# Moving the gating product of a state-space stage from VectorE to GpSimd

## Chip, cores and metric

The kernel runs on one core of a Trainium2 chip. The metric is the device time of one execution of the whole program, in microseconds (us). The program is a stack of eight blocks; the change touches the first of them alone, a bidirectional state-space (Mamba) layer.

## What is computed

The reference adds eight blocks to a residual stream of 32 sequences of 256 tokens, 128 channels each. The first block runs this layer once forward and once on the reversed sequence, each with weights of its own, and adds both results to the stream:

```python
def _mamba(x, ...):                       # D_INNER 256, D_STATE 16, DT_RANK 8
    xc, z = jnp.split(x @ in_w.T, 2, axis=-1)
    xc = silu(causal_depthwise_conv(xc, taps=4) + conv_b)
    dt, Bm, Cm = split(xc @ xp_w.T)       # 8, 16 and 16 columns
    delta = softplus(dt @ dtp_w.T + dtp_b)
    A = -jnp.exp(A_log)
    def step(h, inp):
        u_t, d_t, B_t, C_t = inp
        h = jnp.exp(d_t[..., None] * A) * h + (d_t * u_t)[..., None] * B_t[:, None, :]
        return h, jnp.sum(h * C_t[:, None, :], axis=-1)
    y = scan(step) + xc * Dskip
    y = y * silu(z)                       # the gating product
    return y @ out_w.T
```

The line `y * silu(z)` is what the change moves.

## The kernel before

Channels lie on the partitions, tokens along the free axis. A **unit** q is a tile of 512 tokens in one direction; there are 32 units (16 tiles, two directions), and the 256 inner channels make two halves of 128. Each unit has 16 **steps** n, one for each of the 16 states. The five engines run programs of their own, each a loop over q and n in a fixed order written out by hand, and meet only at counted semaphores. An engine that waits holds up everything behind it in its own program.

What each engine does for a step n of unit q:

- GpSimd (POOL) computes `drive(n)` (L396): `du` times a broadcast row of B, 128x1024, into one of 8 buffers `bu`. It may write a buffer only when the sum of the step 8 before has been taken from it (`summed`).
- ScalarE (ACT) computes `decay(n)` (L599): two exponentials, one for each half, into three PSUM banks `dA`; each waits for the scan three halves earlier.
- VectorE (DVE) runs `scan(n)` (L667), two scans of 512 that read `dA` and overwrite `bu`, and then `weigh(n-1)` (L673), the product with the broadcast row of C. For n = 2 and 7 that product is on GpSimd (L405).
- TensorE (PE) runs `spread_c(n)` (L475), which broadcasts the row of C into PSUM and must come after `weigh(n-1)`, and `reduce(n-4)` (L490), which adds the weighed states to the two banks `ysum`. The reduce of step n is four steps late: `reduce` of step 15 falls into step 3 of the next unit, and step 4 starts the next sum with the skip term (L484), after the old sum has been read.

Into these steps is woven the front of the next unit, on a few of the steps. TensorE: the convolution (L442) in steps 0 to 3, `project_u` (L458) in 5, `project_dt` (L465) in 7 and 8, the gate's projection (L450) in 11 and 12, and the output product `out` (L498, L499) of the unit before in step 6. ScalarE: `take_gate` (L554), `take_conv` (L548) in 3 and 5, the silus of the next unit's `u` (L558) and of this unit's `z` (L562) in step 6 between two loads of the activation table, `take_xdbl` (L568, L569) in 9, `take_pre` (L578) in 10 and 11, `round_rest` (L573) in 10, the softplus (L582 to L591) in 11 to 13, and the copy of the output product into the stream (L604) in step 10. GpSimd: `split_rest` (L356) after `drive(11)`, `split_last` (L365) after `drive(14)`, and `step_size` (L375, L381), which makes the next unit's `delta` and `du`, after `drive(15)`.

The gating product of unit q-1 is VectorE's, after `scan(4)` and `weigh(3)` of unit q. It waits for the last reduce of unit q-1 and writes `du` of that unit over:

```python
            def gated(q):
                dve.wait_ge(summed, NST * (q + 1) + LEAD)
                dve.wait_ge(z_ready, q + 1 + LEAD)
                nc.vector.tensor_tensor(du[:, q % 2, :, :], ysum, z[:, q % 2, :, :], ALU.mult).then_inc(y_ready, 1)
```

Two PSUM banks, `work`, pass between TensorE and ScalarE in the order that `front` lists; a use may begin when the use before the last has been read.

Of the kernel before, what the change touches and what calls it, by code (L numbers as in the profile page):

```python
# [10 lines left out]
ALU = mybir.AluOpType  # L11
# [9 lines left out]
LEAD = 64  # L21

NST = 16
# [222 lines left out]
def mamba(nc, mem, X, U):  # L246
# [10 lines left out]
    LATE = 3  # L257
    DECAYS = 3
    POOLED_C = (2, 7)
    b_rows = mem.scratch["b_rows"]  # L260
    with ExitStack() as ctx:
        def sb(name, shape, dt=F32):
# [18 lines left out]
        ysum = mem.psum[:, 6:8, :]  # L281

        (xpad_ready, work_ready, work_read, u_ready, z_ready, first_ready, rest_ready, second_ready, parts_ready, c_ready, soft_step, soft_ready, delta_ready, du_ready, bu_ready, dA_ready, scanned,
         weighed_vector, weighed_pool, summed, y_ready, zeroed, bc_stored) = ctx.enter_context(signals(
            nc, "mamba", "xpad", "work", "work_read", "u", "z", "first", "rest", "second", "parts", "c_bc", "soft_step", "soft", "delta", "du", "bu", "dA", "scanned",
            "weighed_vector", "weighed_pool", "summed", "y", "zeroed", "bc_stored"))
        b_landed = ctx.enter_context(signals(nc, "mamba_b_landed", *"0123"))
        c_landed = ctx.enter_context(signals(nc, "mamba_c_landed", *"01"))
        block = ctx.enter_context(nc.Block())
# [2 lines left out]


        def front(q):
            return [("conv", q, 0), ("conv", q, 1), ("xdbl", q, 0), ("out", q - 2, 0), ("dt", q, 0), ("dt", q, 1), ("gate", q, 0), ("gate", q, 1)]

        order = [use for q in range(UNITS + 2) for use in front(q) if 0 <= use[1] < UNITS]
        position = {use: i for i, use in enumerate(order)}
# [48 lines left out]
        @block.gpsimd  # L347
        def _(pool):
            nc.gpsimd.memset(xpad[:, :, :, :], 0.0).then_inc(zeroed, 1)

            def split_rest(q):
                pool.wait_ge(first_ready, q + 1 + LEAD)
                pool.sem_inc(PASSED[0], 1)
                pool.wait_ge(work_read, position["xdbl", q, 0] + 1 + LEAD)
                pool.sem_inc(PASSED[0], 1)
                nc.gpsimd.tensor_tensor(rest[:, :], xdbl[:, :], first[:, :], ALU.subtract).then_inc(rest_ready, 1)  # L356

            def split_last(q):
                pool.wait_ge(second_ready, q + 1 + LEAD)
                pool.sem_inc(PASSED[0], 1)  # L360
                pool.wait_ge(rest_ready, q + 1 + LEAD)
                pool.sem_inc(PASSED[0], 1)
                pool.wait_ge(c_ready, C_UNIT * (q - 1) + LEAD)
                pool.sem_inc(PASSED[0], 1)
                nc.gpsimd.tensor_tensor(parts[:, q % 2, :], rest[:, :], second[:, :], ALU.subtract).then_inc(parts_ready, 1)  # L365

            def step_size(q):
                d = q % 2
                pool.wait_ge(soft_ready, q + 1 + LEAD)
                pool.sem_inc(PASSED[0], 1)  # L370
                pool.wait_ge(soft_step, 3 * q + 3 + LEAD)
                pool.sem_inc(PASSED[0], 1)
                pool.wait_ge(dA_ready, 2 * NST * (q - 1) + LEAD)
                pool.sem_inc(PASSED[0], 1)
                nc.gpsimd.tensor_tensor(delta[:, d, :, :], pre[:, :, :], soft[:, :, :], ALU.add).then_inc(delta_ready, 1)  # L375
                if q >= 2:
                    pool.wait_ge(work_ready, position["out", q - 2, 0] + 1 + LEAD)
                    pool.sem_inc(PASSED[0], 1)
                pool.wait_ge(delta_ready, q + 1 + LEAD)
                pool.sem_inc(PASSED[0], 1)  # L380
                nc.gpsimd.tensor_tensor(du[:, d, :, :], delta[:, d, :, :], u[:, d, :, :], ALU.mult).then_inc(du_ready, 1)  # L381

            def drive(q, n):
                J = NST * q + n
                if n == 0:
                    pool.wait_ge(du_ready, q + 1 + LEAD)
                    pool.sem_inc(PASSED[0], 1)
                if n % CHUNK == 0:
                    chunk = J // CHUNK
                    pool.wait_ge(b_landed[chunk % SLOTS], 16 * (chunk // SLOTS + 1) + LEAD)  # L390
                    pool.sem_inc(PASSED[0], 1)
                pool.wait_ge(summed, J - BU + 1 + LEAD)
                pool.sem_inc(PASSED[0], 1)
                slot, row = place(J)
                b = b_all[:, slot, row, :].unsqueeze(1).to_broadcast([D, 2, T])
                nc.gpsimd.tensor_tensor(bu[:, J % BU, :, :], du[:, q % 2, :, :], b, ALU.mult).then_inc(bu_ready, 1)  # L396

            def weigh(J):
                pool.wait_ge(scanned, 2 * J + 2 + LEAD)
                pool.sem_inc(PASSED[0], 1)  # L400
                q, n = J // NST, J % NST
                pool.wait_ge(c_landed[q % 2], 16 * (q // 2 + 1) + LEAD)
                pool.sem_inc(PASSED[0], 1)
                c = c_rows[:, q % 2, POOLED_C.index(n), :].unsqueeze(1).to_broadcast([D, 2, T])
                nc.gpsimd.tensor_tensor(bu[:, J % BU, :, :], bu[:, J % BU, :, :], c, ALU.mult).then_inc(weighed_pool, 1)  # L405

            split_rest(0)
            split_last(0)
            step_size(0)
            for q in range(UNITS):  # L410
                more = q + 1 < UNITS
                for n in range(NST):
                    J = NST * q + n
                    drive(q, n)
                    if n == 11 and more:
                        split_rest(q + 1)
                    if n == 14 and more:
                        split_last(q + 1)
                    if J >= LATE and by_pool(J - LATE):
                        weigh(J - LATE)  # L420
                    if n == 15 and more:
                        step_size(q + 1)
            for J in range(NST * UNITS - LATE, NST * UNITS):
                if by_pool(J):
                    weigh(J)

        @block.tensor
        def _(pe):
# [49 lines left out]
            def reduce(J):  # L478
                q, n = J // NST, J % NST
                d = q % 2  # L480
                if n == 0:
                    pe.wait_ge(y_ready, q + LEAD)
                    for h in range(HALVES):
                        nc.tensor.matmul(ysum[:, h, :], mem.skip[:, d, h, :], u[:, d, h, :], start=True, stop=False, skip_group_check=True)  # L484
                if by_pool(J):
                    pe.wait_ge(weighed_pool, pool_until[J + 1] + LEAD)
                else:
                    pe.wait_ge(weighed_vector, vector_until[J + 1] + LEAD)
                for h in range(HALVES):
                    last = nc.tensor.matmul(ysum[:, h, :], mem.ident, bu[:, J % BU, h, :], start=False, stop=(n == NST - 1),  # L490
                                            skip_group_check=True)
                last.then_inc(summed, 1)
# [16 lines left out]
            for q in range(UNITS):  # L509
                more = q + 1 < UNITS  # L510
                for n in range(NST):
# [3 lines left out]
                    if more:  # L515
                        if n < 4:
                            convolve(q + 1, n // 2, n % 2)
                        if n == 5:
                            project_u(q + 1)
                    if n == 6 and q >= 1:  # L520
                        out(q - 1)
                    if more:
                        if n in (7, 8):
                            project_dt(q + 1, n - 7)
                        if n in (11, 12):
                            project_gate(q + 1, n - 11)
            for J in range(NST * UNITS - LATE - 1, NST * UNITS):
# [4 lines left out]
        def _(act):  # L532
# [55 lines left out]
            def softplus_ln(q):  # L588
                act.wait_ge(soft_step, 3 * q + 2 + LEAD)
                nc.scalar.activation(soft[:, :, :], soft[:, :, :], ACT.Ln, bias=mem.one, scale=1.0).then_inc(soft_step, 1)  # L590
                nc.scalar.activation(pre[:, :, :], pre[:, :, :], ACT.Relu).then_inc(soft_ready, 1)  # L591

            def decay(q, n):
                if n == 0:
                    act.wait_ge(delta_ready, q + 1 + LEAD)
# [27 lines left out]
            for q in range(UNITS):  # L623
                more = q + 1 < UNITS
                for n in range(NST):
# [2 lines left out]
                        take_gate(q, 1)  # L628
                    if more and n in (3, 5):
                        take_conv(q + 1, int(n > 3))  # L630
                    if n == 6:
                        if more:
                            silu_u(q + 1)
                        silu_z(q)
                        nc.scalar.preload_act_table_set(LN_AND_EXP)
                    if n == 10 and q >= 1:
                        out(q - 1)
                    if more:
                        if n == 9:
# [11 lines left out]
                        if n == 15:  # L651
                            take_gate(q + 1, 0)
                            if q + 2 < UNITS:
                                load(q + 2)
            out(UNITS - 1)

        @block.vector
        def _(dve):
# [13 lines left out]
                dve.wait_ge(scanned, 2 * J + 2 + LEAD)  # L672
                nc.vector.tensor_tensor(bu[:, J % BU, :, :], bu[:, J % BU, :, :], c_bc.unsqueeze(1).to_broadcast([D, 2, T]), ALU.mult).then_inc(weighed_vector, 1)  # L673

            def gated(q):
                dve.wait_ge(summed, NST * (q + 1) + LEAD)
                dve.wait_ge(z_ready, q + 1 + LEAD)
                nc.vector.tensor_tensor(du[:, q % 2, :, :], ysum, z[:, q % 2, :, :], ALU.mult).then_inc(y_ready, 1)

            dve.wait_ge(zeroed, 2 + LEAD)  # L680
            for q in range(UNITS):
                for n in range(NST):
                    J = NST * q + n
                    scan(J)
                    if J >= 1 and not by_pool(J - 1):
                        weigh(J - 1)
                    if n == LATE + 1 and q >= 1:
                        gated(q - 1)
            weigh(NST * UNITS - 1)
            gated(UNITS - 1)  # L690

# [2721 lines left out]
```

## Time and profile before

| | us |
|---|---|
| median of 3 executions | 5727.92 (5727.39 to 5729.35) |
| span of the profiled execution | 5727.6 |
| state-space stage, first scan to last copy into the stream | 118.8 to 1884.4 |
| one unit, from one gating product to the next | 54.76 |

The profiled execution's span, from its first to its last instruction, is 0.3 us under the median of the timed ones, so sums made against the profile can be read against the median as they are. Times in rows are us from the start of the span. Units repeat: the same row stands about 54.7 us later in the next one.

### The profile page before, as it was taken

How to read it: one execution, taken by the hardware profiler on the slowest of the kernel's cores; microseconds unless marked ns; L12 is line 12 of the kernel's file. 1: busy time of each engine (PE TensorE's matmuls, PEld its weight loads, DVE VectorE, ACT ScalarE, POOL GpSimd, SP SyncE). 2: the span in 40 equal slices, each digit the busy share in tenths (PEclk: the TensorE clock that was granted, in tenths of full speed). 3: DMA queues.
4: the chain of work that ended last, by engine and by line, in shares of the span. 5: the costliest groups of instructions: out<-in, count | busy, mean ns of one | idle time of the engine just before them, and what ended most of it. 6: DMA issues, size and time to landing. Idle time of an engine off the chain costs nothing. (4 is left out here: it accounts for less than half of the span.)

```text
span 5727.6 us, 82016 instructions
## 1 busy us (share of the span) xinstructions
PE 4806.0 (84%) x23949; PEld 2649.0 (46%) x24066; DVE 4213.8 (74%) x6527; ACT 3084.3 (54%) x5279; POOL 3258.7 (57%) x2343
## 2 busy tenths in 40 slices
PE   5898888988888788997877999984997799884997
PEld 1333333333333343444433555542885355542886
DVE  5999999999999386034755888864885566664885
ACT  5666666666666355234644777851331577751331
POOL 3889889898898163113623444445343555546333
PEclk8999999999999899999988999987997899987998
DMA  2233333322222000200001333302664343412565
GB/s 84 86 116 124 135 127 120 135 101 90 82 93 75 7 0 0 90 0 0 0 8 43 94 93 87 86 22 76 193 194 146 85 97 97 99 27 78 181 195 182
DMA packets 209606, 508.01 MB, mean 89 GB/s; under 512 B 32592, under 2 KB 57552, under 8 KB 197840
## 3 DMA queue, kind: packets, MB, share of 16 engines
q1 hardware_dynamic: 190096, 464.92, 26.3%
q0 software_dynamic: 18176, 37.79, 1.8%
q8 instruction: 178, 2.92, 0.2%
q14 instruction: 196, 1.61, 0.1%
q10 hardware_dynamic: 960, 0.79, 0.1%
HBM read 381.73 MB, written 121.63 MB: 88 GB/s over the span
## 5 line engine op out<-in xcount | busy, mean ns | idle before, releaser
L396 POOL TENSOR_TENSOR mamba_bu<-mamba_du,mamba_b_all 128x1024 f32<-128x1024 f32 x512 | 1199.2, 2359 | 184.7 <-PE psum L490 169.4
L667 DVE TENSOR_TENSOR_SCAN mamba_bu<-psum,mamba_bu 128x512 f32<-128x512 f32 x1024 | 1188.9, 1204 | 68.0 <-POOL mamba_bu L396 34.0
L490 PE MATMUL psum<-mamba_bu,consts 128*128 128x512 f32 x2048 | 965.7, 594 | 8.3 <-issue 5.1
L599 ACT ACTIVATE psum<-mamba_delta,A 128x510 f32<-128x510 f32 x1024 | 682.8, 683 | 388.1 <-DVE mamba_bu L667 374.8
L1948 POOL DMA_INDIRECT results<-ffn_moe_y_rows,ffn_moe_row_of x312 | 302.3, 969 | 482.9 <-DVE ffn_moe_y_rows L2097 401.5
L490 PEld LDWEIGHTS psum<-mamba_bu,consts 128*128 128x128 f32 x2048 | 392.8, 192 | 347.2 <-issue 328.9
L673 DVE TENSOR_TENSOR mamba_bu<-mamba_bu,psum 128x1024 f32<-128x1024 f32 x448 | 536.0, 1196 | 5.9 <-remote 1.9
L2035 ACT ACTIVATE ffn_moe_act<-ffn_moe_act 128x512 f32<-128x512 f32 x344 | 216.8, 630 | 589.5 <-DVE ffn_moe_act L2063 589.5
L2467 POOL TENSOR_TENSOR loc_q_bd<-loc_q_max,weights_l1a 128x512 fp32r<-128x512 f32 x256 | 275.0, 1104 | 358.9 <-DVE loc_q_max L2723 351.0
L2467 POOL TENSOR_TENSOR cau_q_bd<-cau_q_max,weights_l1b 128x512 fp32r<-128x512 f32 x256 | 258.5, 1043 | 240.1 <-DVE cau_q_max L2723 174.5
L2714 DVE TENSOR_REDUCE cau_top<-psum 128x2 f32<-128x512 f32 (+1 forms) x384 | 258.4, 691 | 182.8 <-PE psum L2537 166.0
L2152 POOL DMA_INDIRECT pairs<-ffn_sent,ffn_slots x256 | 251.0, 980 | 169.5 <-issue 75.6
L2534 PE MATMUL psum<-consts 128*128 128x256 bf16 (+1 forms) x1024 | 272.2, 307 | 79.2 <-DVE cau_top L2714 34.4
L2714 DVE TENSOR_REDUCE loc_top<-psum 128x2 f32<-128x512 f32 (+1 forms) x384 | 261.0, 686 | 93.2 <-PE psum L2537 83.1
L1989 PEld LDWEIGHTS psum<-ffn_moe_w_down,ffn_moe_act 128*128 128x128 f32 x2496 | 320.3, 191 | 19.3
L1989 PE MATMUL psum<-ffn_moe_w_down,ffn_moe_act 128*128 128x128 f32 x2496 | 328.0, 274 | 0.0
L475 PE MATMUL psum<-mamba_parts,consts 128*128 128x512 bf16 x384 | 148.4, 387 | 204.0 <-DVE mamba_bu L673 204.0
L2063 DVE TENSOR_SCALAR ffn_moe_act<-psum 128x512 f32<-128x512 f32 x344 | 237.0, 689 | 107.4 <-PE psum L1960 107.1
L2631 ACT ACTIVATE psum<-consts 128x512 f32<-128x512 bf16 x508 | 305.7, 602 | 16.2
L1958 PE MATMUL psum<-ffn_moe_x,ffn_moe_w_gu 128*128 128x512 f32 x624 | 274.7, 440 | 3.0 <-DVE ffn_moe_x L2058 3.0
L2628 ACT ACTIVATE loc_powers<-psum 128x512 f32<-128x512 f32 x384 | 226.9, 592 | 87.1 <-PE psum L2563 80.0
L2628 ACT ACTIVATE cau_powers<-psum 128x512 f32<-128x512 f32 x384 | 225.2, 593 | 72.6 <-PE psum L2563 70.7
(441 smaller groups left out, 11032.5 us busy)
## 6 DMA issues: line engine op xcount, KB each, us to landing
mamba_b_all<-b_rows SPq DMA_DIRECT2D x256, 512.0 KB, 4.5
ffn_moe_w_gu<-gate_up_parts SPq DMA_DIRECT2D x78, 1024.0 KB, 5.2
pairs<-empty_rows SPq DMA_DIRECT2D x16, 2112.0 KB, 9.6
ffn_moe_got<-pairs SPq DMA_DIRECT2D x78, 264.0 KB
ffn_moe_w_down<-in_l_moe SPq DMA_DIRECT2D x78, 256.0 KB, 2.7
mamba_c_rows<-b_rows SPq DMA_DIRECT2D x32, 512.0 KB
qk_rows<-loc_qk SPq DMA_DIRECT2D x16, 1024.0 KB, 8.2
ffn_moe_back<-results SPq DMA_DIRECT2D x32, 512.0 KB, 4.7
```

The costliest lines, as they stand in the source:

```text
L396: nc.gpsimd.tensor_tensor(bu[:, J % BU, :, :], du[:, q % 2, :, :], b, ALU.mult).then_inc(bu_ready, 1)
L490: last = nc.tensor.matmul(ysum[:, h, :], mem.ident, bu[:, J % BU, h, :], start=False, stop=(n == NST - 1), skip_group_check=True)
L599: nc.scalar.activation(by_seq(dA[i % DECAYS])[:, :, 1:S], by_seq(delta[:, q % 2, h, :])[:, :, 1:S], ACT.Exp, scale=mem.A[:, q % 2, h * NST ...
L667: nc.vector.tensor_tensor_scan(bu[:, J % BU, h, :], dA[i % DECAYS], bu[:, J % BU, h, :], 0.0, ALU.mult, ALU.add).then_inc(scanned, 1)
L673: nc.vector.tensor_tensor(bu[:, J % BU, :, :], bu[:, J % BU, :, :], c_bc.unsqueeze(1).to_broadcast([D, 2, T]), ALU.mult).then_inc(weighed_ ...
L1948: nc.gpsimd.indirect_dma_start(results, bass.IndirectOffsetOnAxis(row_of[:, b % RING, s:s + 1], 0), y_rows[:, b % RING, s, :], None).then_ ...
L1958: nc.tensor.matmul(to, weights[0], x[:, i % 2, 0, :], start=True, stop=False)
L1989: last = nc.tensor.matmul(mem.bank[4 + i % 2][:, s * D:(s + 1) * D], act[:, g % 4, s * 128:(s + 1) * 128], w_down[:, i % HELD, c * D:(c + ...
L2467: last = nc.gpsimd.tensor_tensor(q_bd[:, s % 2, g, :, :], q_max[:, s % 2, g, :].unsqueeze(1).to_broadcast([128, GH, 128]), w["quarter"].un ...
L2628: nc.scalar.activation(powers[:, number % PT, :], mem.bank[T_BANK[number % 2]], ACT.Exp, scale=SCALE).then_inc(powers_ready, 1)
L2631: nc.scalar.activation(mem.bank[T_BANK[number % 2]].rearrange("p (h q) -> p h q", h=GH), t_seeds[number + 2].unsqueeze(1).to_broadcast([12 ...
L2714: nc.vector.tensor_reduce(top[:, s % 2, MAX_ROW + g + 32 * i:MAX_ROW + g + 32 * (i + n - 1) + 1:32], mem.bank[S_BANK[number % 2]].rearrang ...
```

## The change

The gating product becomes a GpSimd instruction. GpSimd doesn't read PSUM here, so ScalarE first copies the two banks of the sum to `du` (`take_y`, in step 5 after `take_conv`), and GpSimd then multiplies `du` by `z` in place (`gated`, after `drive(8)`). TensorE's skip term now waits for ScalarE's copy (`y_taken`) and no longer for the product. The output product moves from step 6 to step 10 on TensorE, behind `project_dt`, and its copy into the stream from step 10 to 13 on ScalarE. The silu of z moves from step 6 to step 2, with a table load before and after it of its own.

```diff
+    GATED = 8
         def front(q):
-            return [("conv", q, 0), ("conv", q, 1), ("xdbl", q, 0), ("out", q - 2, 0), ("dt", q, 0), ("dt", q, 1), ("gate", q, 0), ("gate", q, 1)]
+            return [("conv", q, 0), ("conv", q, 1), ("xdbl", q, 0), ("dt", q, 0), ("dt", q, 1), ("out", q - 2, 0), ("gate", q, 0), ("gate", q, 1)]
...
         @block.gpsimd
+            def gated(q):
+                d = q % 2
+                pool.wait_ge(y_taken, q + 1 + LEAD)
+                pool.sem_inc(PASSED[0], 1)
+                pool.wait_ge(z_ready, q + 1 + LEAD)
+                pool.sem_inc(PASSED[0], 1)
+                nc.gpsimd.tensor_tensor(du[:, d, :, :], du[:, d, :, :], z[:, d, :, :], ALU.mult).then_inc(y_ready, 1)
...
                     drive(q, n)
+                    if n == GATED and q >= 1:
+                        gated(q - 1)
...
+            gated(UNITS - 1)
         @block.tensor
                 if n == 0:
-                    pe.wait_ge(y_ready, q + LEAD)
+                    pe.wait_ge(y_taken, q + LEAD)
...
-                    if n == 6 and q >= 1:
-                        out(q - 1)
                     if more:
                         if n in (7, 8):
                             project_dt(q + 1, n - 7)
+                    if n == 10 and q >= 1:
+                        out(q - 1)
...
         @block.scalar
+            def take_y(q):
+                act.wait_ge(summed, NST * (q + 1) + LEAD)
+                nc.scalar.activation(du[:, q % 2, :, :], ysum, ACT.Identity).then_inc(y_taken, 1)
...
                     if more and n in (3, 5):
                         take_conv(q + 1, int(n > 3))
-                    if n == 6:
-                        if more:
-                            silu_u(q + 1)
+                    if n == 2:
                         silu_z(q)
                         nc.scalar.preload_act_table_set(LN_AND_EXP)
-                    if n == 10 and q >= 1:
+                    if n == 5 and q >= 1:
+                        take_y(q - 1)
+                    if n == 6 and more:
+                        silu_u(q + 1)
+                        nc.scalar.preload_act_table_set(LN_AND_EXP)
+                    if n == 13 and q >= 1:
                         out(q - 1)
...
+            take_y(UNITS - 1)
             out(UNITS - 1)
         @block.vector
-            def gated(q):
-                dve.wait_ge(summed, NST * (q + 1) + LEAD)
-                dve.wait_ge(z_ready, q + 1 + LEAD)
-                nc.vector.tensor_tensor(du[:, q % 2, :, :], ysum, z[:, q % 2, :, :], ALU.mult).then_inc(y_ready, 1)
...
-                    if n == LATE + 1 and q >= 1:
-                        gated(q - 1)
...
-            gated(UNITS - 1)
```

## Rows read from the trace of the kernel before

**Rows 1.** Busy time by engine in two units (PE, PEld, DVE, ACT, POOL, clock, DMA).

```profile
844.00:953.00 109.00, 96.08 (x228) 39.44 (x231) 105.68 (x94) 70.69 (x103) 97.14 (x45) 1.00 0.37 128
```

**Rows 2.** Groups of VectorE instructions: busy us, mean ns, idle before, releasers.

```profile
L667 DVE TENSOR_TENSOR_SCAN mamba_bu<-psum,mamba_bu 128x512 f32<-128x512 f32 x1024 | 1188.9, 1204 | 68.0 <-POOL mamba_bu L396 34.0 <-ACT psum L599 32.7
...
L678 DVE TENSOR_TENSOR mamba_du<-psum,mamba_z 128x1024 f32<-128x1024 f32 x32 | 39.2, 1224 | 22.2 <-PE psum L490 22.2
```

**Rows 3.** Waits of the stage: us in total, times, longest.

```profile
POOL mamba_bu L396 <- PE psum L490: 169.4, 128, 4.9
```

**Rows 4.** Timeline of VectorE: start, us, instruction, idle before it and releaser.

```profile
902.29 1.22 DVE L678 TENSOR_TENSOR mamba_du<-psum,mamba_z 128x1024 f32<-128x1024 f32 x1 [0.50 <-PE psum L490]
...
923.80 2.33 DVE L667 TENSOR_TENSOR_SCAN mamba_bu<-psum,mamba_bu 128x512 f32<-128x512 f32 x2
...
940.60 2.33 DVE L667 TENSOR_TENSOR_SCAN mamba_bu<-psum,mamba_bu 128x512 f32<-128x512 f32 x2
...
950.68 4.71 DVE L667 TENSOR_TENSOR_SCAN mamba_bu<-psum,mamba_bu 128x512 f32<-128x512 f32 x4
...
957.05 1.22 DVE L678 TENSOR_TENSOR mamba_du<-psum,mamba_z 128x1024 f32<-128x1024 f32 x1 [0.50 <-PE psum L490]
...
961.54 2.33 DVE L667 TENSOR_TENSOR_SCAN mamba_bu<-psum,mamba_bu 128x512 f32<-128x512 f32 x2
...
966.06 2.34 DVE L667 TENSOR_TENSOR_SCAN mamba_bu<-psum,mamba_bu 128x512 f32<-128x512 f32 x2 [1.07 <-ACT psum L599]
```

**Rows 5.** Timeline of TensorE: spread_c(0), and the skip term in step 4.

```profile
944.18 0.38 PE L475 MATMUL psum<-mamba_parts,consts 128*128 128x512 bf16 x1 [1.34 <-DVE mamba_bu L673]
...
958.78 1.88 PE L484 MATMUL psum<-mamba_u,skip 128*128 128x512 f32 x4
```

**Rows 6.** Timeline of ScalarE in steps 2, 5 and 6.

```profile
945.21 0.69 ACT L599 ACTIVATE psum<-mamba_delta,A 128x510 f32<-128x510 f32 x1 [1.56 <-DVE mamba_bu L667]
...
958.76 0.69 ACT L548 ACTIVATE mamba_u<-psum,weights_mamba 128x512 f32<-128x512 f32 x1 [3.77 <-PE psum L442]
959.35 1.29 ACT L599 ACTIVATE psum<-mamba_delta,A 128x510 f32<-128x510 f32 x2
960.66 1.28 ACT L558 ACT_TABLE_LOAD   x1
...
962.92 1.04 ACT L562 ACTIVATE mamba_z<-mamba_z 128x1024 f32<-128x1024 f32 x1
963.97 1.28 ACT L635 ACT_TABLE_LOAD   x1
965.27 2.74 ACT L599 ACTIVATE psum<-mamba_delta,A 128x510 f32<-128x510 f32 x4
```

**Rows 7.** Timeline of GpSimd from drive(8) to the next unit's drive(0), one unit earlier.

```profile
907.80 4.67 POOL L396 TENSOR_TENSOR mamba_bu<-mamba_du,mamba_b_all 128x1024 f32<-128x1024 f32 x2 [3.00 <-PE psum L490]
...
913.38 2.36 POOL L396 TENSOR_TENSOR mamba_bu<-mamba_du,mamba_b_all 128x1024 f32<-128x1024 f32 x1 [0.91 <-PE psum L490]
915.70 2.35 POOL L405 TENSOR_TENSOR mamba_bu<-mamba_bu,mamba_c_rows 128x1024 f32<-128x1024 f32 x1
...
924.25 4.67 POOL L396 TENSOR_TENSOR mamba_bu<-mamba_du,mamba_b_all 128x1024 f32<-128x1024 f32 x2 [0.46 <-PE psum L490]
...
937.59 4.67 POOL L396 TENSOR_TENSOR mamba_bu<-mamba_du,mamba_b_all 128x1024 f32<-128x1024 f32 x2 [0.37 <-POOL mamba_du L381]
```

**Rows 8.** Timeline of ScalarE where it waits for split_rest.

```profile
921.51 0.72 ACT L573 ACTIVATE mamba_second<-mamba_rest,weights_mamba 128x512 bf16<-128x512 f32 x1 [1.43 <-POOL mamba_rest L356]
922.14 1.28 ACT L599 ACTIVATE psum<-mamba_delta,A 128x510 f32<-128x510 f32 x2
```

**Rows 9.** Timeline of the last unit: skip term after an idle stretch, last product, output product.

```profile
1833.60 3.78 PE L484 MATMUL psum<-mamba_u,skip 128*128 128x512 f32 x4 [0.53 <-DVE mamba_du L678]
...
1879.49 1.23 DVE L678 TENSOR_TENSOR mamba_du<-psum,mamba_z 128x1024 f32<-128x1024 f32 x1 [7.36 <-PE psum L490]
1880.86 1.96 PE L498 MATMUL psum<-mamba_du,out_proj 128*128 128x512 f32 x4 [1.41 <-DVE mamba_du L678]
```

More of the change, by code:

```diff
@@ L283, in mamba @@
         (xpad_ready, work_ready, work_read, u_ready, z_ready, first_ready, rest_ready, second_ready, parts_ready, c_ready, soft_step, soft_ready, delta_ready, du_ready, bu_ready, dA_ready, scanned,
-         weighed_vector, weighed_pool, summed, y_ready, zeroed, bc_stored) = ctx.enter_context(signals(
+         weighed_vector, weighed_pool, summed, y_taken, y_ready, zeroed, bc_stored) = ctx.enter_context(signals(
             nc, "mamba", "xpad", "work", "work_read", "u", "z", "first", "rest", "second", "parts", "c_bc", "soft_step", "soft", "delta", "du", "bu", "dA", "scanned",
-            "weighed_vector", "weighed_pool", "summed", "y", "zeroed", "bc_stored"))
+            "weighed_vector", "weighed_pool", "summed", "y_taken", "y", "zeroed", "bc_stored"))
         b_landed = ctx.enter_context(signals(nc, "mamba_b_landed", *"0123"))
@@ L524, in _ @@
                             project_dt(q + 1, n - 7)
+                    if n == 10 and q >= 1:
+                        out(q - 1)
+                    if more:
                         if n in (11, 12):
```

## The prediction

> **What bounds the kernel now.** I read the busy time by stretches first, then the groups and waits of the stage, then the engines' timelines over one unit. In two units VectorE is busy 105.68 of 109 us, GpSimd 97.14, TensorE 96.08 at full clock, ScalarE 70.69 [rows 1]. By shares VectorE is the bound, and the change takes 32 instructions of 1.22 us from it [rows 2]. But three engines lie within a tenth of each other and are tied by eight buffers and fixed orders, so what counts is where in the unit each is late.
>
> The unit lasts 957.05 - 902.29 = 54.76 us [rows 4]. From step 10 on VectorE runs flat out, a step in 3.36 us ((940.60 - 923.80)/5, five scans). Two of the 16 steps have no weigh of their own and take about 2.36 (half of the 4.71 at 950.68) [rows 4]. 14 x 3.36 + 2 x 2.36 = 51.8; the other 3.0 us are mostly the gating product (1.22), the wait before it (0.50), and 1.07 us at scan(7), which waits for ScalarE [rows 4]: decay(7) stands behind two table loads and two silus, 960.66 to 965.27, 4.61 us [rows 6]. All that lies in steps 4 to 7, and there the reader is to look at TensorE: after spread_c(0) at 944.18 it goes from one matmul to the next, through the convolutions, to the skip term at 958.78 [rows 5]. ScalarE's take_conv of step 5 waits for the last convolution, 3.77 us, until 958.76 [rows 6].
>
> GpSimd waits 169.4 us for TensorE's sums, 5.3 us in each of 32 units [rows 3]. This looks like room for one more product, but it lies at fixed places: 3.00 us in front of drive(8), then 0.91 at drive(10) and 0.46 at drive(13), the rest in front of drive(4) [rows 7]. What lies before drive(8) can't be used for work that comes after it.
>
> **The change, part by part.** Rows 7 and 8 are of the unit before the one in rows 4 to 6; 54.76 is added where they meet. "Late" is against the same point of a unit before.
>
> *VectorE loses the product:* up to 1.22 + 0.50 us of a unit, if what follows is ready.
>
> *Silu of z in step 2, with loads of its own.* It takes 1.28 + 1.04 + 1.28 = 3.6 us by the rows of step 6 [rows 6]. ScalarE would start it when decay(2) ends, 945.21 + 0.69 = 945.90, end at 949.5, and have the first half of decay(3) at 950.2; scan(3) begins at 950.68 [rows 4, 6]. So it costs nothing, with 0.4 us to spare; the cover is ScalarE's wait on VectorE (1.56 us a step there [rows 6]). Were the session longer than that, scan(3) would slip by the difference, at most 1 us.
>
> *The copy `take_y` in step 5.* It stands behind take_conv in ScalarE's order, so it can't start before 958.76 + 0.59 = 959.35, where decay(6) starts now [rows 6], though the sum it reads has been complete since 957.05, when the product started on it [rows 4]. The trace has no 1024-wide copy from PSUM on ScalarE. Bounds: 1.04, the silu of as many elements [rows 6], and 1.22, VectorE's read of the same two banks [rows 4]; I take 1.06, as it is ScalarE's. TensorE's skip term is behind it now. The release takes 0.14, as from the last product's end (1879.49 + 1.23 = 1880.72) to the matmul at 1880.86 [rows 9]; below, nothing. So the skip term starts at 960.55 and not at 958.78 [rows 5]: 1.8 us late, between 1.6 (0.57 + 1.04) and 1.9 (0.57 + 1.22 + 0.14). Behind it in TensorE's order are reduce(0), spread_c(5), project_u and all else. Drive(8) waits for reduce(0), so GpSimd is 1.8 late there.
>
> *ScalarE in steps 5 and 6.* Decay(6) slips by 1.06, and the session of silu_u is shorter by silu_z's 1.05 (962.92 to 963.97 [rows 6]). Decay(7), and scan(7), come at 966.1 as before [rows 4]. The 1.07 us of stall go over into waits for decay(6) and spread_c(5): VectorE gets back none of the 1.22, 0.50 and 1.07.
>
> *The output product, later on TensorE.* This takes three pairs of matmuls, about 2.6 us, out of step 6. What follows is spread_c(8), which waits for take_xdbl on ScalarE in step 9 anyway, so nothing is gained. In step 10 TensorE has time again (a step's spread_c and reduce take about 2 of 3.36 us), and spread_c(11) is not due before weigh(11). No cost. The copy into the stream in step 13 delays the softplus's last parts by its own length, under a us; GpSimd, which waits for them, is over 3 us late itself by then (below). If that cover were gone, it would cost that length.
>
> *The product on GpSimd.* 2.32 us, the pitch of its 1024-wide instructions (915.70 - 913.38 [rows 7]). It stands behind drive(8). Behind it: drive(9), drive(10), weigh(7), drive(11), split_rest, and all up to drive(0) of the next unit. Its own inputs are there by then.
>
> A pair of scans takes 2.33 us at 923.80, with GpSimd at work, and 2.33 us at 961.54, with GpSimd waiting for drive(8) [rows 4, 7], so GpSimd at work costs VectorE nothing that these rows show. The Trainium skill has a rule that speaks against the change here ("Perfetto Trace Analysis", Optimizing Scalar/DVE Operations): the two share an SBUF read port, so moving work between them might not help. By that rule VectorE might lose up to the product's length again, 2.32 us a unit, and the sum below would be 5870; by the rows it stays.
>
> **Where the lateness ends.** Against before, split_rest comes 1.8 (drive(8) late) + 2.32 (the product) - 0.91 (the wait at drive(10), used up) = 3.2 us late. ScalarE's round_rest in step 10 waits for it already (1.43 us), and decay(11) stands behind round_rest [rows 8]. Before, decay(11)'s first half ended at 922.14 + 0.69 = 922.83, and with a release of 0.1 scan(11) could have begun at 922.93; it began at 923.80 [rows 4, 8]. Room: 0.87. So scan(11) comes 3.2 - 0.87 = **2.34 us late, in each unit**. A second path says nearly the same: drive(0) of the next unit is late by 3.2 - 0.46 (drive(13)'s wait), with room of 940.60 - 939.95 - 0.1 = 0.55 (drive(0) 937.59 + 2.36 [rows 4, 7]): 2.2 us. After scan(11) VectorE runs flat out to the next scan(0), and the next unit starts with the same distances, so 2.34 is what a unit grows by.
>
> **The sum.** Units 1 to 30 have both a gating product and a next unit: 30 x 2.34 = 70. Ends: unit 0 has no take_y, and its session in step 6 is shorter by a silu, -0.5; the last unit has no front to make, about 0; its own product, at the end, was 1.23 us [rows 9] and becomes a copy and a GpSimd product, 1.06 + 2.36 with one more release, +2.3. Sum +72: 5727.9 + 72 = **5800 us**. With 1.6 to 1.9 for the copy and 0.3 us of doubt in the room for scan(11), a unit grows by 1.84 to 2.74: 5785 to 5812.
>
> **Rivals.**
>
> *Faster: VectorE is the bound.* If the unit shrank by what left VectorE (1.22 + 0.50 + 1.07 = 2.8 us), the time would be 5727.9 - 30 x 2.8 = 5644. The shares speak for it [rows 1]. It needs drive(8) early: from its start to the next scan(0) there are 33.3 us of work in a row (that path before, 940.60 - 907.80 = 32.8, less its slack of 0.91 and 0.87, plus 2.32), so that a unit of 52 would want drive(8) 18.7 us after scan(0). Now it is at 907.80 + 54.76 - 940.60 = 21.96, and TensorE works without a break before it [rows 4, 5, 7]. It decides if drive(8) starts less than 21.5 us after scan(0) (54.76 - 33.3). The Trainium skill's rule ("Perfetto Trace Analysis", Identifying the Most-Contended Engine) has the engine of highest occupancy as the bound, which is VectorE here, and would side with this rival; the waits of rows 3 and 7 say otherwise. 10%.
>
> *Nearly hidden.* If the copy were done before TensorE wants it, GpSimd would be late only by the product: 2.32 - 0.91 - 0.87 = 0.54 us a unit, 5727.9 + 16 + 2 = 5746. Against it stands the order: take_conv comes first. 8%. That some of it is gained back elsewhere, so that no change shows (within 0.2%, 11 us, about what a measurement of this kernel can't tell from none): 5%.
>
> *TensorE loses its clock.* It would stand idle for 1.6 us in front of the skip term. After an idle stretch in the last unit the four skip matmuls took 3.78 us, not 1.88 [rows 5, 9]: that is the lower clock. If it fell in each unit, skip term and reduce(0) would take some 2.7 us more: 5800 + 30 x 2.7 = 5880. But idle stretches such as the 1.34 us before spread_c(0) leave the clock at 1.00 [rows 1, 5]. 5%.
>
> *VectorE and GpSimd in each other's way*, as a mechanism of this kernel: a product that holds VectorE for its own 2.32 us on top, 5800 + 30 x 2.32 = 5870. Against it stand the equal scans of rows 4. 2%.
>
> **Numbers.** The forecast 70%, with a range of its own of 5785 to 5812. Range for 8 in 10: from the nearly hidden case to somewhat above the likeliest: 5745 to 5830. Slower by over 0.2%: 70 + 8 + 5 + 2 = 85%. Same: 5%. Faster: 10%.
>
> **What would show it.** The unit, gating product to gating product, at 57.1 us; the skip term 1.8 us after spread_c(4) with ScalarE as releaser; scan(7) no earlier after scan(0) than the 25.5 us of now (966.06 - 940.60); GpSimd without waits from drive(8) to drive(0), with about 4.8 us in front of drive(8); a new wait of VectorE for decay of over 2 us, once in each of 30 units, at scan(11), with ScalarE's wait in front of round_rest grown from 1.43 to over 4; no wait at scan(3). I would be wrong if the copy came earlier than ScalarE's order lets it, if GpSimd's product were faster than its other products, or if scan(11) had more room than I read.

## The result and the profile after

The changed kernel takes **5831.9 us** (median of 4, 5823.6 to 5837.2) against 5727.7 before: a ratio of 1.0181, 95% interval 1.0169 to 1.0193. It is slower, as forecast, but by 104 us and not by 72, and so 2 us above the range for 8 in 10 (5745 to 5830). The profiled execution (5830.2 us) has a span of 5828.4.

The units tell where the 104 us are. Between the first and the 31st copy `take_y` (195.94 to 1936.51) lie 30 units, 98.7 us more than between the products of before. They come in sizes: ten of 56.97 us, 15 of 58.1, one of 59.8, three of 61.5, and the last, which ends in the first steps of the unit without a front to make, of 55.2. The forecast was 57.1 for all. Here are stretches of one unit each: two of the first size, one of the second and one of the longest (us, then busy time of PE, PEld, DVE, ACT, POOL, TensorE's clock, DMA):

```profile
721.00:778.00 57.00, 50.09 (x116) 20.35 (x116) 52.40 (x47) 38.99 (x55) 51.08 (x24) 0.97 0.36 122
...
835.00:892.00 57.00, 48.77 (x116) 19.74 (x116) 52.26 (x47) 38.97 (x56) 51.07 (x24) 1.00 0.36 122
...
1007.00:1065.00 58.00, 51.51 (x116) 20.89 (x116) 52.46 (x47) 38.94 (x55) 51.03 (x24) 0.94 0.35 120
...
427.00:489.00 62.00, 54.90 (x116) 22.04 (x116) 53.28 (x47) 39.56 (x56) 51.49 (x24) 0.89 0.33 113
```

The same instructions, and the length goes with the granted clock: 0.97 or 1.00 in the ten short units, 0.94 at 58.1, 0.91 at 59.8, 0.89 at 61.5. Before, it was 1.00 from 195 to 1810 us. So there are two losses, a steady one of 2.2 us a unit, and one that comes with the clock, in the units at 0.94 and less.

**The steady loss**, in the unit from 721 on, whose scan(0) was at 759.29 - 56.96 = 702.33. L608 is `take_y`, L414 the moved product. ScalarE's, GpSimd's and VectorE's timelines:

```profile
720.49 0.69 ACT L561 ACTIVATE mamba_u<-psum,weights_mamba 128x512 f32<-128x512 f32 x1 [3.77 <-PE psum L454]
721.08 1.02 ACT L608 ACTIVATE mamba_du<-psum 128x1024 f32<-128x1024 f32 x1
721.98 1.30 ACT L616 ACTIVATE psum<-mamba_delta,A 128x510 f32<-128x510 f32 x2
...
741.08 0.72 ACT L586 ACTIVATE mamba_second<-mamba_rest,weights_mamba 128x512 bf16<-128x512 f32 x1 [4.97 <-POOL mamba_rest L357]
```

```profile
726.03 2.36 POOL L397 TENSOR_TENSOR mamba_bu<-mamba_du,mamba_b_all 128x1024 f32<-128x1024 f32 x1 [4.76 <-PE psum L502]
728.35 2.35 POOL L414 TENSOR_TENSOR mamba_du<-mamba_du,mamba_z 128x1024 f32<-128x1024 f32 x1
730.66 4.65 POOL L397 TENSOR_TENSOR mamba_bu<-mamba_du,mamba_b_all 128x1024 f32<-128x1024 f32 x2
...
739.89 1.16 POOL L357 TENSOR_TENSOR mamba_rest<-mamba_xdbl,mamba_first 128x512 f32<-128x512 f32 x1
```

```profile
722.77 2.34 DVE L688 TENSOR_TENSOR_SCAN mamba_bu<-psum,mamba_bu 128x512 f32<-128x512 f32 x2 [0.85 <-ACT psum L616]
726.10 1.22 DVE L694 TENSOR_TENSOR mamba_bu<-mamba_bu,psum 128x1024 f32<-128x1024 f32 x1 [0.99 <-PE psum L487]
727.75 2.34 DVE L688 TENSOR_TENSOR_SCAN mamba_bu<-psum,mamba_bu 128x512 f32<-128x512 f32 x2 [0.43 <-ACT psum L616]
...
740.49 1.22 DVE L694 TENSOR_TENSOR mamba_bu<-mamba_bu,psum 128x1024 f32<-128x1024 f32 x1 [1.27 <-PE psum L487]
742.48 2.34 DVE L688 TENSOR_TENSOR_SCAN mamba_bu<-psum,mamba_bu 128x512 f32<-128x512 f32 x2 [0.77 <-ACT psum L616]
...
759.29 2.33 DVE L688 TENSOR_TENSOR_SCAN mamba_bu<-psum,mamba_bu 128x512 f32<-128x512 f32 x2
```

The copy starts 0.59 us after take_conv and takes 1.02. Drive(8) starts 23.70 us after scan(0) (726.03 - 702.33) instead of 21.96, split_rest is 3.07 us late, and ScalarE waits 4.97 us for it [rows 8: 1.43]. Scan(7) is 25.42 us after scan(0), as before [rows 4: 25.46]: the time that the product left, with the wait before it and most of the 1.07 us that scan(7) waited, is now spent in waits of 0.85, 0.99 and 0.43. Scan(11) is 2.19 us late (742.48 - 702.33 = 40.15, before 37.96).

In this unit TensorE's clock fell for a while (0.97 above), so that the lateness shows in two places, as a wait of weigh(9) for spread_c and one of scan(11). In the unit from 835, at 1.00, scan(11) is as late and stands in one wait, for decay(11), as forecast ("over 2 us"):

```profile
856.44 2.34 DVE L688 TENSOR_TENSOR_SCAN mamba_bu<-psum,mamba_bu 128x512 f32<-128x512 f32 x2 [2.17 <-ACT psum L616]
```

So a short fall costs nothing here: VectorE would have waited for decay(11) anyway.

**The clock.** TensorE's timeline of the unit from 1007 on, steps 6 to 9. L477 is project_dt, behind the wait for take_xdbl:

```profile
1015.54 3.60 PE L502 MATMUL psum<-mamba_bu,consts 128*128 128x512 f32 x8
1020.29 1.09 PE L477 MATMUL psum<-mamba_xdbl,weights_mamba 8*128 8x512 f32 x2 [1.15 <-ACT mamba_xdbl L582]
1021.31 0.39 PE L487 MATMUL psum<-mamba_parts,consts 128*128 128x512 bf16 x1
1021.54 2.66 PE L502 MATMUL psum<-mamba_bu,consts 128*128 128x512 f32 x4
1024.13 2.07 PE L477 MATMUL psum<-mamba_xdbl,weights_mamba 8*128 8x512 f32 x2
1026.13 0.61 PE L487 MATMUL psum<-mamba_parts,consts 128*128 128x512 bf16 x1
1026.53 3.27 PE L502 MATMUL psum<-mamba_bu,consts 128*128 128x512 f32 x4
```

Four matmuls that take 1.88 us at full clock take 2.66 and 3.27. The same rows before, at full clock throughout, with the output product (L498, L499) just ahead of them:

```profile
914.76 1.02 PE L499 MATMUL psum<-X,consts 128*128 128x512 f32 x2
915.61 1.88 PE L490 MATMUL psum<-mamba_bu,consts 128*128 128x512 f32 x4
917.85 1.09 PE L465 MATMUL psum<-mamba_xdbl,weights_mamba 8*128 8x512 f32 x2 [0.35 <-ACT mamba_xdbl L569]
918.87 0.39 PE L475 MATMUL psum<-mamba_parts,consts 128*128 128x512 bf16 x1
```

TensorE waited 0.35 us there and waits 1.15 now, as the output product no longer fills the time. The rows give about that length: 0.35 and the 2.58 us of the output product (967.79 to 970.37 one unit later), less the 1.8 us that TensorE is late since the skip term. With the low clock spread_c(9) is late, VectorE waits for it, and GpSimd meets late sums further on. Waits of the changed kernel (before: VectorE's weigh had next to none, GpSimd's were 169.4 [rows 3]). Of VectorE's 98.0 us, 35 are the steady waits of 0.99 and 0.18 us in each unit:

```profile
POOL mamba_bu L397 <- PE psum L502: 202.9, 113, 4.8
...
ACT mamba_second L586 <- POOL mamba_rest L357: 151.3, 31, 5.0
...
DVE mamba_bu L694 <- PE psum L487: 98.0, 119, 2.5
```

The account: 29 units x 2.22 (56.97 less the unit of before) = 64; excess of the longer ones 15 x 1.1 + 2.8 + 3 x 4.5 = 33; last unit 1.2; both ends 2. Together 101, the difference of the spans.

### The profile page after: what moved, and what is told of

Its sections match the earlier page's. It is cut to its first block and busy times, and to the rows that moved or that the text cites. A ratio compares the mean times of both kernels' runs of the same rounds, so it can differ in the third digit from the quotient of the medians.

```text
span 5828.4 us, 82260 instructions
## 1 busy us (share of the span) xinstructions
PE 4898.5 (84%) x24066; PEld 2678.3 (46%) x24066; DVE 4195.4 (72%) x6495; ACT 3191.3 (55%) x5373; POOL 3331.1 (57%) x2375
## 5 line engine op out<-in xcount | busy, mean ns | idle before, releaser
L502 PE MATMUL psum<-mamba_bu,consts 128*128 128x512 f32 x2048 | 1024.6, 628 | 0.0
L502 PEld LDWEIGHTS psum<-mamba_bu,consts 128*128 128x128 f32 x2048 | 410.6, 200 | 397.8 <-issue 378.0
L487 PE MATMUL psum<-mamba_parts,consts 128*128 128x512 bf16 x448 | 178.7, 399 | 155.8 <-DVE mamba_bu L694 155.8
```

## Experiments

Three theories of the loss were set against each other: the chain behind drive(8) and TensorE's clock (G); ScalarE's extra table session and copy (S); the clock, but lost to the new wait in front of the skip term (W). Each kernel was timed beside the kernel before on the same chip; unit lengths are from copy to copy, or product to product, in the profile, without the last of the 30. (The first expectation counts 13 units of 56.97 us; there are ten.)

| kernel | us | ratio to before, 95% interval | unit, us | clock, 190 to 1840 |
|---|---|---|---|---|
| changed kernel | 5831.9 | 1.0169 to 1.0193 | 56.97 to 61.5 | 0.95 |
| 1: output product in step 6 | 5793.2 | 1.0102 to 1.0136 | 56.97 to 57.64 | 0.98 |
| 2: copy ahead of take_conv | 5775.5 | 1.0067 to 1.0115 | 55.23 to 62.2 | 0.97 |
| 3: product moved, nothing else | 5796.1 | 1.0105 to 1.0139 | 56.98 to 57.65 | 0.98 |
| 4: weigh(4) for weigh(7) on GpSimd | 5752.5 | 1.0032 to 1.0065 | 55.80 | 1.00 |
| 5: output product later, alone | 5831.2 | 1.0166 to 1.0211 | 58.0 in most | 0.94 |
| 6: silu of z early, alone | 5717.0 | 0.9971 to 0.9992 | 54.36 | 1.00 |
| 7: edits 1 and 2 | 5747.8 | 1.0023 to 1.0048 | 55.23 to 55.9 | 0.99 |
| 8: mended | 5705.8 | 0.9955 to 0.9978 | 54.11 | 1.00 |
| 9: changed kernel, gap filled | 5790.9 | 1.0092 to 1.0126 | 56.98 | 1.00 |
| 10: edit 5, gap filled | 5725.3 | 0.9989 to 1.0008 | 54.81 | 1.00 |
| 11: z early, take_conv later | 5711.9 | 0.9963 to 0.9984 | 54.37 | 1.00 |

**1. Output product back in step 6.**

```diff
+                    if n == 6 and q >= 1:
+                        out(q - 1)
...
-                    if n == 10 and q >= 1:
-                        out(q - 1)
```

> The changed kernel with the output product back in step 6 of TensorE's program and in step 10 of ScalarE's. In the changed kernel 13 of 30 units last 56.97 us and the others 58.1 to 61.5, with a lower granted clock on TensorE behind its wait for take_xdbl. Theory G: GpSimd's chain behind drive(8) sets 56.97 us, and the rest is the clock, which falls because the output product no longer fills TensorE's time before that wait. By it the clock stays at 1.00, every unit lasts 57.0 us, and the time is 5728 + 30 x 2.22 + 2 = 5797 us. Rival W: the clock falls because of the wait for take_y's copy in front of the skip term (1.48 us); that wait stays, so the clock falls as before and the time stays near 5832. Rival S: ScalarE's extra table session and copy cost the time; then this edit changes nothing, 5832.

As G has it (5797): all units near 57, W and S are out by 39 us. The clock is not quite 1.00: step 10 is now without the output product, and TensorE's wait of 2.1 us for weigh(10), which stands in every unit, is followed by a short fall in 15 of the 30:

```profile
615.79 0.39 PE L487 MATMUL psum<-mamba_parts,consts 128*128 128x512 bf16 x1 [2.12 <-DVE mamba_bu L693]
616.02 3.43 PE L502 MATMUL psum<-mamba_bu,consts 128*128 128x512 f32 x4
```

**2. The copy ahead of take_conv.**

```diff
+                    if n == 5 and q >= 1:
+                        take_y(q - 1)
                     if more and n in (3, 5):
                         take_conv(q + 1, int(n > 3))
-                    if n == 5 and q >= 1:
-                        take_y(q - 1)
```

> The changed kernel with take_y ahead of take_conv in ScalarE's step 5, so that the copy falls into the time in which ScalarE waits for the convolution. Theory G: the skip term is on time again, drive(8) too, and split_rest is late by 2.32 - 0.91 = 1.4 us instead of 3.2; scan(11) by 0.54. A unit lasts 54.76 + 0.54 = 55.3 us where the clock holds, 5728 + 16 + 2 = 5746 us; if the clock still falls behind the wait for take_xdbl, up to 1.1 us a unit more, 5780. Rival W: the wait for the copy was what let the clock fall; then the clock is 1.00 throughout, 5746. Rival S (ScalarE's load): the same instructions as before on ScalarE, 5832.

The shortest unit is 55.23, where 55.3 was worked out: one order of two lines was worth 1.7 us a unit. But the clock still falls, though TensorE doesn't wait for the copy now: W is out. TensorE's wait before project_dt is 1.98 us in every unit, and the clock falls behind it in 13 of the 30, of which 12 last 57.2 us or more. S is out too, as ScalarE does the same work.

**3. Only the product moved** (the silu of z back to step 6, the output product to steps 6 and 10).

> Only the product is moved: ScalarE's copy and GpSimd's product stay, the silu of z goes back to step 6 into one table session with u's, the output product back to step 6 and 10. Theory G: as in the run with the output product in step 6, 5797 us; the session is longer again and scan(7) comes 1.05 us later, but scan(11) waits for round_rest anyway, until 16.5 us after drive(8). Rival S: two table loads a unit less, 2.57 us of ScalarE, so up to 30 x 2.57 = 77 us less than with two sessions, 5720 to 5755.

5796, as with the second session in step 2 (run 1: 5793). Two table loads a unit cost nothing that shows; S is out.

**4. GpSimd's second weigh product from step 4.**

```diff
-    POOLED_C = (2, 7)
+    POOLED_C = (2, 4)
```

> The changed kernel, with the second of GpSimd's two weigh products taken from step 4 and not from step 7, so that it comes after drive(7), where GpSimd waits for TensorE, and not behind drive(8). VectorE gets weigh(7) and loses weigh(4). Theory G: 2.32 us less behind drive(8); split_rest is 0.9 us late, and scan(11) on time. VectorE, flat out from scan(7), has one product more there, +1.1 us: a unit of 54.76 + 1.1 = 55.9 us, 5728 + 33 + 2 = 5763 us with the clock at 1.00, up to 5810 if it falls as in the changed kernel. Rival S: no change, 5832.

With 2.3 us less behind drive(8) every unit lasts 55.80 (55.9 expected), so the chain was the bound. (The time, 5752.5, is 10 us under the 5763 expected; 4 of them lie in the last of the 30 units, of 51.2 us.) The clock was 1.00 throughout, though TensorE still waits, 0.93 us before project_dt and 1.7 before the skip term.

**5 and 6. The other parts of the change, each alone on the kernel before.**

> The kernel before, with one part of the change alone: the output product in step 10 of TensorE and step 13 of ScalarE. The product stays on VectorE, nobody waits for a copy. Theory G: without the output product in step 6, TensorE waits for take_xdbl for 1.15 us and not for 0.35, the clock falls behind that in many units, spread_c(9) is late, and VectorE, which has no slack from scan(7) on, waits for it: up to 1.6 us a unit, 5735 to 5775 us. Rival W: it takes the wait for take_y's copy too; then the clock holds and the time stays at 5728.

> The kernel before, with another part alone: the silu of z in step 2 in a table session of its own. Theory G: it is hidden in step 2 and shortens the session in step 6 by 1.05 us, so that scan(7) comes up to 1.07 us earlier; but project_dt can't follow by more than 0.35 us behind the output product, and scan(11) by no more than its room of 0.87. So 0.35 to 0.87 us a unit, 5702 to 5718 us. Rival S: two more table loads cost ScalarE 2.57 us a unit, which shows as a stall of VectorE at scan(3): slower, 5735 to 5800.

Run 5 went beyond G's range: the later output product alone costs 102 us, as much as the whole change. TensorE's timeline, steps 6 to 8:

```profile
1010.96 3.60 PE L490 MATMUL psum<-mamba_bu,consts 128*128 128x512 f32 x8
1017.49 2.04 PE L465 MATMUL psum<-mamba_xdbl,weights_mamba 8*128 8x512 f32 x2 [2.93 <-ACT mamba_xdbl L570]
1019.46 0.61 PE L475 MATMUL psum<-mamba_parts,consts 128*128 128x512 bf16 x1
1019.86 3.62 PE L490 MATMUL psum<-mamba_bu,consts 128*128 128x512 f32 x4
```

The wait has grown to 2.93 us, which is 0.35 and the 2.58 of the output product, and nearly all of steps 7 and 8 runs at half clock. VectorE, without slack here, waits for each late spread_c; in the changed kernel the chain on GpSimd makes VectorE wait at scan(11) anyway, and hides part of it. Units of the same clock show how much: one at 0.94 is 3.3 us longer than the unit before here, and 1.1 longer than 56.97 there; one at 0.97 is 1.8 longer here, and not longer there. So the parts don't add: +70 (product), +102 (output product), -12 (silu of z) make +104.

**7. Edits 1 and 2 together.**

> The changed kernel with take_y ahead of take_conv and the output product back in step 6 and 10. Theory G: no late drive(8) and no long wait before project_dt: 55.23 us in every unit at a clock of 1.00, 5728 + 30 x 0.47 + 2 = 5744 us. If the clock has another cause, some units stay at 57.2 as in the run with take_y first, 5775.

5747.8 (5744 expected), units of 55.23 to 55.9: no late drive(8), and no wait before project_dt. The wait for weigh(10) is 2.15 us, as in run 1, and the clock falls behind it in 14 of the 30 units.

**8. Mended:** edits 2 and 4, and

```diff
-                    if more and n in (3, 5):
+                    if more and n in (3, 6):
                         take_conv(q + 1, int(n > 3))
```

> The changed kernel with three edits: take_y ahead of take_conv, take_conv of step 5 moved behind decay(6), and GpSimd's second weigh product from step 4, in the time in which it waits for reduce(0), and not from step 7. Theory G: drive(8) is on time, nothing is added behind it, scan(7) comes 2.2 us earlier (at 963.85 in the unit that was read, as decay(7) then follows the session at 963.1), and VectorE has one product more behind it, 1.1 us: a unit of 53.65 us, 5728 - 33 + 2 = 5697 us, faster than both kernels, if the clock holds; up to 5727 if it falls by as much as 1 us a unit. Rival S (ScalarE's extra session and copy are the cost): slower than before, 5750 or more.

0.3% faster than the kernel before, with 54.11 us a unit where 53.65 was worked out. What is missing stands in VectorE's waits: TensorE, without a break since spread_c(0), brings spread_c(5) late, and then decay(7) is not there.

```profile
1060.74 1.22 DVE L694 TENSOR_TENSOR mamba_bu<-mamba_bu,psum 128x1024 f32<-128x1024 f32 x1 [1.32 <-PE psum L487]
1062.67 2.34 DVE L688 TENSOR_TENSOR_SCAN mamba_bu<-psum,mamba_bu 128x512 f32<-128x512 f32 x2 [0.70 <-ACT psum L616]
```

**9 and 10. The gap filled.** Is it the idle time, or the place of the output product? In both kernels with the late output product, matmuls that nobody reads go in front of project_dt, two in run 9 and three in run 10; project_dt then overwrites what they wrote:

```diff
                 to = claim(("dt", q, h))
+                if h == 0 and q >= 2:
+                    for _ in range(2):
+                        nc.tensor.matmul(to, mem.ident, u[:, q % 2, 0, :], start=True, stop=True)
```

> The changed kernel, with two matmuls added in front of project_dt's first one while TensorE waits for take_xdbl (they write into the bank that project_dt then overwrites, so the result is not changed). The output product stays in step 10. Theory G: the idle stretch before project_dt is what lets the clock fall, not the place of the output product as such; with it filled (1.7 us of work for a gap of 1.2) the clock stays near 1.00 and every unit lasts 57.0 us: 5797 us, less than without the added work. Rival: the added work only delays spread_c(8), and the units stay at 57 to 61.5: 5832 or more.

> The kernel before with the output product later alone (5831 us), and three matmuls added in front of project_dt, 2.6 us for a gap of 2.9. Theory G: the clock holds, spread_c(8) comes about as in the kernel before, and the time returns to it: 5728 us, up to 5740. Rival: the later output product is itself the cost, by the time that it takes in step 10: 5800 or more.

Work whose result is never read makes the changed kernel 41 us faster and gives run 5 back all of its loss (5831 to 5725). In run 9 project_dt (L480) follows the added matmuls (L478) without a wait; the wait before the skip term (L499) is still there:

```profile
1044.50 1.98 PE L499 MATMUL psum<-mamba_u,skip 128*128 128x512 f32 x4 [1.48 <-ACT mamba_du L611]
...
1055.33 1.88 PE L478 MATMUL psum<-mamba_u,consts 128*128 128x512 f32 x4
1057.14 1.12 PE L480 MATMUL psum<-mamba_xdbl,weights_mamba 8*128 8x512 f32 x2
```

Run 10 with the added matmuls (L466), then the two stretches, runs 9 and 10:

```profile
1022.85 3.60 PE L493 MATMUL psum<-mamba_bu,consts 128*128 128x512 f32 x8
1026.28 2.74 PE L466 MATMUL psum<-mamba_u,consts 128*128 128x512 f32 x6
1029.28 1.12 PE L468 MATMUL psum<-mamba_xdbl,weights_mamba 8*128 8x512 f32 x2 [0.26 <-ACT mamba_xdbl L573]
```

```profile
190.00:1840.00 1650.00, 1462.18 (x3479) 594.10 (x3479) 1513.64 (x1333) 1127.60 (x1564) 1478.79 (x667) 1.00 0.31 106
```

```profile
190.00:1840.00 1650.00, 1518.00 (x3658) 633.23 (x3657) 1600.60 (x1416) 1070.05 (x1532) 1469.64 (x662) 1.00 0.32 109
```

With the clock at 1.00 every unit of run 9 lasts 56.98 us, the steady loss alone. Run 10 has its output product in step 10 and is as fast as the kernel before, so that place itself costs nothing that shows.

**11. Silu of z early and take_conv behind decay(6), the product still on VectorE.**

> The kernel before with the silu of z in step 2 and take_conv of step 5 behind decay(6); the product stays on VectorE. Does the moved product earn anything in the mended version? With the silu of z early alone a unit lasts 54.36 us and VectorE's waits are 0.50 before the product, 0.2 at scan(7) and 0.62 for spread_c(8), which stands behind the output product on TensorE. With scan(7) earlier by 0.2 the wait for spread_c(8) grows by as much: 54.36 us a unit, 5715 us. The mended version has 54.11; if this one is as fast, the moved product earned nothing there.

5711.9, at 54.37 us a unit: take_conv's place adds nothing here. The mended kernel's unit is 0.26 us shorter, but the intervals of the two times overlap, so the times don't show that the moved product earns anything.

## Why the prediction was wrong

- **The bound, right.** GpSimd's place behind drive(8), not VectorE's share, sets the unit: 56.97 us against 57.1 forecast; run 4 took 2.3 us out of that chain, run 2 the lateness in front of it, and both units came out within 0.1 of what that gives.
- **The copy, right:** 1.02 us long (1.06 taken), drive(8) late by 1.74 (1.8). **Scan(7) no earlier, right** (25.42 against 25.46). **Silu of z in step 2, right:** hidden; run 6 even gains by it, as its session no longer stands before scan(7).
- **Scan(11), right and a little over-sized:** 2.19 us late, not 2.34. Units 1 to 30 would have made 70 us by the forecast; 29 of 2.22 and the last make 66.
- **The output product, wrong, and the step that failed.** For step 6 it says "so nothing is gained", and asks no further: that the wait for take_xdbl stays was right, but the output product filled it. Without it, TensorE idles 1.15 us before project_dt, its clock falls, and 33 us go by the units of the profile (41 by the times of the changed kernel and run 9). In the sum, taking the output product out of step 6 stood at nothing. "No cost" for its new place in step 10 held (run 10).
- **The rival on TensorE's clock had the mechanism at another place.** It was put before the skip term, at 2.7 us in each unit and 5%. Run 2, without that wait, keeps the fall, run 9 keeps that wait and has no fall, and runs 9 and 10 show the place. I looked for idle time that the change adds with a wait, and not for idle time that it uncovers by taking work away.
- **The other rivals.** "Faster" failed on its own condition: drive(8) starts 23.70 us after scan(0), and not less than 21.5. "Nearly hidden" needed the copy first; run 2 has that order, and its shortest units grow by 0.47 us (0.54 worked out). VectorE and GpSimd in each other's way: the prediction's pair of scans at 961.54 was only half beside an idle GpSimd, as drive(8) starts at 962.56 there (907.80 + 54.76). The changed kernel has cleaner ones, and they are equal: 2.34 us at 722.77, in GpSimd's wait for drive(8), and 2.34 at 727.75, beside its drive and the moved product.

Open: why the clock falls in one unit and not in the next behind the same wait, and stays down longer in some than in others. Five units of the changed kernel had the wait of 1.15 us and no fall; with waits of 1.98 us in run 2 the clock fell in fewer units than with 1.15. How much a unit loses follows from how far its clock went down.

## What to carry over

Work on TensorE that stands before a wait may be what keeps its clock up: before it is moved away, read how long the engine then idles, and what is behind that wait and has no slack. In a loop of engines tied by buffers, an engine's total idle time is no room: work that stands behind the point where the engine is released makes the chain longer, and the idle time ahead of that point takes only work whose inputs are there by then, as in run 4. Parts of a change are to be timed alone: here one part was worth -12 us and was hidden under two that cost 70 and 102.

## What the runs showed of the hardware

TensorE's granted clock fell from 2.4 to 1.2 GHz behind waits, or shortly before their end, of 1.15 us (changed kernel, in 25 of 30 units), 1.98 (run 2, 13), 2.1 (runs 1 and 7, 15 and 14) and 2.93 (run 5, all 30), in otherwise busy stretches. With 0.26 (run 10), 0.35 (before) and 0.93 (run 4) at project_dt it held. The length of a wait alone doesn't decide: waits of 1.48 us (run 9) and 1.69 (run 4) before the skip term left it at 1.00 in every unit. Two matmuls a unit whose result nobody reads, 1.88 us in the rows, were worth 41 us. A ScalarE copy of 1024 elements from PSUM took 1.02 us, and GpSimd's product 2.35, as its others.
